# Second attention with two fp32r parts in two row groups, rows moved from SBUF to SBUF, and one unused matmul ahead of each maximum tile

### Which function is being tuned?

```
xn = layer_norm(x, g1, b1)                       # D = 256
q, k, v = (xn @ Wq), (xn @ Wk), (xn @ Wv)        # split in H = 16 heads of dk = 16
scores = einsum('bhqd,bhkd->bhqk', q, k) / sqrt(dk)
attn = softmax(scores, axis=-1)                  # 1024 keys
o = einsum('bhqk,bhkd->bhqd', attn, v) @ Wo
x = x + o
... layer_norm, gate over 8 experts, top 2, experts (256 -> 128 -> 256) on all tokens
```

### Which lines change?

The parts of q and k become two fp32r parts (high and rest) where they were three of bf16. The stack has 3 positions of 16 rows instead of 6 (48 rows, 50 with the shift rows). Keys 0 to 511 lie in partitions 0 to 49, keys 512 to 1023 in 64 to 113, and the queries in both. So each matmul of scores takes 48 or 50 rows, and two that follow one another lie in different row groups. The DRAM tensors are gone: each position of each head is a DMA of its own from SBUF to SBUF, 12 a head, and the shift rows take 4 DMAs where they took 2. The transposed scores have three banks, the weighed values one; turned heads use the banks of the maxima. An unused matmul (128 rows, 512 columns) is put ahead of each `max_tile` of heads 2 to 15. The unused matmuls ahead of the first maximum are 4 instead of 38. Normalising z moves from VectorE to GpSimd.

```diff
-PARTS = 3
-NPOS = 6
+PARTS = 2
+NPOS = 3
+ROWS = 64
+        PART_OF = ((0, 0, 1), (0, 1, 0))
...
-            def load_stack(stack, rows, sems, j):
-                sp.dma_start(stack[0:STACK, j % SLOTS, :], rows[DK * j:DK * j + DK, :, :]
-                             .rearrange("r a s -> (r a) s")).then_inc(sems[j % SLOTS], 16)
+            def load_rows_of(which, g, j, c):
+                stack, loaded_sems = ((q_stack, q_loaded), (k_stack, k_loaded))[which]
+                m, row = j // (NH // K), DK * (j % (NH // K))
+                first = PARTS * (K * c + m)
+                for n in range(NPOS):
+                    to = ROWS * g + DK * n
+                    sp.dma_start(stack[to:to + DK, j % SLOTS, :].bitcast(F32),
+                                 (q_pair, k_pair)[which][row:row + DK, first + PART_OF[which][n], :].bitcast(F32))\
+                        .then_inc(loaded_sems[j % SLOTS], 16)
...
             def load_shift(j):
-                sp.wait_ge(max_read, transposed_step(j))
-                for row, src in ((STACK, neg_hi), (STACK + 1, neg_lo)):
-                    sp.dma_start(q_stack[row:row + 1, j % SLOTS, :].rearrange("o (t p) -> o t p", p=P),
-                                 src[:, j % 2, :]).then_inc(shift_loaded[j % SLOTS], 16)
+                sp.wait_ge(max_read, STEP["maxima", j])
+                for n in range(SHIFT_ROWS):
+                    for g in range(2):
+                        row = ROWS * g + STACK + n
+                        sp.dma_start(q_stack[row:row + 1, j % SLOTS, :].bitcast(F32), negated[:, j % 2, n, :].bitcast(F32))\
+                            .then_inc(shift_loaded[j % SLOTS], 16)
...
+            sp.wait_ge(prepared, 3)
+            sp.wait_ge(rest_done, 1)
             for j in range(SLOTS):
-                load_stack(q_stack, q_dram, q_loaded, j)
...
+                load_keys(j, 0)
+            sp.wait_ge(rest_done, 3)
+            for j in range(SLOTS):
+                load_queries(j)
+            sp.wait_ge(rest_done, 5)
+            for j in range(SLOTS):
+                load_keys(j, 1)
...
                 if j + SLOTS < NH:
                     sp.wait_ge(st_ready, T * (j + 1))
-                    load_stack(q_stack, q_dram, q_loaded, j + SLOTS)
-                    load_stack(k_stack, k_dram, k_loaded, j + SLOTS)
+                    load_queries(j + SLOTS)
+                    for c in range(C):
+                        load_keys(j + SLOTS, c)
...
+                fill(max_bank(step), fills)
+                for g in range(2):
+                    rows = group_rows(g, STACK)
+                    mm = pe.matmul(banks[:, max_bank(step) + g, :], q_stack[rows, slot, P * q:P * q + P],
+                                   k_stack[rows, slot, :], start=True, stop=True)
...
+                n, slot, rows, column = T * j + s, j % SLOTS, group_rows(s % 2, STACK + SHIFT_ROWS), P * (s // 2)
+                if n >= ST_BANKS:
+                    pe.wait_ge(exp_done, n - ST_BANKS + 1)
+                pe.matmul(banks[:, ST + n % ST_BANKS, :], k_stack[rows, slot, column:column + P], q_stack[rows, slot, :],
                           start=True, stop=True).then_inc(st_ready, 1)
...
             for j in range(NH):
+                more = j + 2 < NH
+                for i in range(T // 2):
+                    transposed_scores(j, 2 * i)
+                    transposed_scores(j, 2 * i + 1)
+                    if i == 1 and j + 1 < NH:
+                        transpose_maxima(j + 1)
+                    if i == 3 and j > 0:
                         transpose_head(j - 1)
+                    if more:
+                        max_tile(j + 2, i, 1)
+                    for s in (2 * i - 4, 2 * i - 3):
+                        if s >= 0:
+                            weigh_values(j, s)
+                        elif j > 0:
+                            weigh_values(j - 1, T + s)
```

More of the change, by code:

```diff
@@ L194, in build @@
         squares = sb("squares", [P, 2, D])
-        neg_hi, neg_lo = (flat(squares)[0:TH, n * P:(n + 1) * P].bitcast(BF16)
-                          .rearrange("r (u p) -> r u p", u=2) for n in range(2))
+        negated = flat(squares)[0:TH, :].bitcast(F32R).rearrange("r (u n p) -> r u n p", u=2, n=2)
         ssq = sb("ssq", [P, T, 2])
@@ L325, in build, with unit_pair @@
         AV_BANK = (4, 5, 0, 1)
-        unit_stored = [semaphore(f"unit_stored{n}") for n in range(len(UNITS))]
-        def unit_parts(n):
+        PART_OF = ((0, 0, 1), (0, 1, 0))
+        def unit_pair(n):
             which, m, c, _ = UNITS[n]
-            return (q_parts, k_parts)[which][:, PARTS * m:PARTS * m + PARTS, HALF * c:HALF * c + HALF]
-        ST, PV, LAG = 4, 6, 3
+            first = PARTS * (K * c + m)
+            return (q_pair, k_pair)[which][:, first:first + PARTS, :]
+        ST, ST_BANKS, PV = 4, 3, 7
         DIRECT = 2
-        WO_BANK, LAST_BANK = 2, ((0, 1, 0, 1), (4, 5, 6, 3))
+        WO_BANK, LAST_BANK = 2, ((1, 2, 1, 2), (5, 6, 3, 0))
         GATE_BANK, UP_BANK, DOWN_BANK, FINAL_BANK = 6, (7, 0, 1), (2, 4), (7, 0, 1, 4)
@@ L342, in last_out, with max_bank_turns, max_bank, key_tile @@
             return banks[:, LAST_BANK[n][t], column:column + D]
[L343 to L349, removed]
+        def max_bank_turns():
+            yield from (("tile", 0, q) for q in range(TH))
+            yield "maxima", 0
+            yield from (("tile", 1, q) for q in range(TH))
+            for j in range(NH - 2):
+                yield "tile", j + 2, 0
+                yield "maxima", j + 1
+                yield "tile", j + 2, 1
+                yield "tile", j + 2, 2
+                if j > 0:
+                    yield "head", j - 1
+                yield "tile", j + 2, 3
+            yield from (("maxima", NH - 1), ("head", NH - 3), ("head", NH - 2), ("head", NH - 1))
+        STEP = {turn: n + 1 for n, turn in enumerate(max_bank_turns())}
+        LATE_BANK = {STEP["head", NH - 3]: 3, STEP["head", NH - 2]: 0, STEP["head", NH - 1]: 4}
+        def max_bank(step):
+            return LATE_BANK.get(step, 2 * ((step - 1) % 2))
+        def key_tile(s):
+            return s // 2 + TH * (s % 2)
+        def group_rows(g, many):
+            return slice(ROWS * g, ROWS * g + many)
         xb = a["x"].rearrange("(t p) d -> p t d", p=P)
@@ L356, in _ @@
         def _(sp):
[L357 to L367, removed]
@@ L467, in _ @@
             ln_z.wait_roots(pool, len(own_pairs) - 1)
-            pool.memset(k_stack[STACK:STACK + SHIFT_ROWS, :, :], 1.0).then_inc(prepared, 1)
-            pool.wait_ge(prepared, 2)
+            for g in range(2):
+                pool.memset(k_stack[ROWS * g + 32:ROWS * g + ROWS, :, :].bitcast(F32), 1.0).then_inc(prepared, 1)
+            pool.wait_ge(prepared, 3)
             pool.memset(vh[:, :, :, :], 1.0).then_inc(prepared, 1)
@@ L494, in _ @@
                 head_values(j)
+                if j == 1:
+                    ln_z.wait_roots(pool, PAIRS - 1)
+                    for t in range(TH):
+                        ln_z.normalise(pool, t, z[:, t, :], tok[:, t, :]).then_inc(z_done, 1)
             for g in range(len(own_pairs)):
@@ L656, in copy_o @@
                 if j >= 2:
[L657 to L658 removed]
+                    act.wait_ge(max_ready, STEP["head", j - 2])
+                act.activation(o_out[:, j % 2, :], banks[:, PV, 0:QUARTER], ACT.Copy).then_inc(o_copied, 1)
             def attention_hi(k):
@@ L666, in _ @@
                     exponential(j, kt)
-                    if kt == LAG and j > 0:
+                    if kt == 3 and j > 0:
                         copy_o(j - 1)
@@ L774, in unit_rest @@
                 which, m, c, bank = UNITS[n]
[L775 to L779, removed]
+                dve.wait_ge(unit_hi, n + 1)
+                own = unit_pair(n)
+                dve.scalar_tensor_tensor(out=own[:, 1, :], in0=banks[:, bank, :],
+                                         scalar=1.0 if which else DK ** -0.5, in1=own[:, 0, :].bitcast(F32),
                                          op0=ALU.mult, op1=ALU.subtract).then_inc(rest_done, 1)
@@ L878, in _, with tile_maximum @@
             unit_rest(5)
-            for t in range(TH):
-                ln_z.normalise(dve, t, z[:, t, :], tok[:, t, :]).then_inc(z_done, 1)
-            def tile_maximum(j, q, step):
+            def tile_maximum(j, q):
+                step = STEP["tile", j, q]
                 dve.wait_ge(max_ready, step)
-                dve.tensor_reduce(maxima[:, j % 2, q:q + 1], banks[:, 2 * ((step - 1) % 2):2 * ((step - 1) % 2) + 2, :],
+                dve.tensor_reduce(maxima[:, j % 2, q:q + 1], banks[:, max_bank(step):max_bank(step) + 2, :],
@@ L899, in divide_head @@
             def divide_head(j):
-                turned = banks[:, PV + j % 2, QUARTER:QUARTER + P].rearrange("p (u r) -> p u r", u=TH)
-                dve.wait_ge(o_turned, j + 1)
+                step = STEP["head", j]
```

(80 more changed lines are left out.)

175 lines of the change are left out of this document (67 added, 108 removed).

### What does the profiler show before the change?

How to read it: one execution, slowest core, us unless ns; L and a number is a source line. 1 busy time by engine, 2 the same in 40 slices (tenths; PEclk the granted TensorE clock), 3 DMA queues, 4 the chain that set the end, 5 groups by cost and what they waited for, 6 DMA issues and landing times.

```text
span 330.3 us, 6313 instructions; the slowest of 8 cores (327.6 to 330.3 us)
## 1 busy us (share of the span) xinstructions
PE 308.8 (94%) x2502; PEld 223.2 (68%) x2502; DVE 215.2 (65%) x425; ACT 185.9 (56%) x341; POOL 68.6 (21%) x72
## 2 busy tenths in 40 slices
PE   8979799999999999998999999999999999999980
PEld 4868778989989988977854444444444446578970
DVE  4674835245255784883279888888888873567576
ACT  1537869279468077046204777777677777333440
POOL 2131200910950134143300000000000000010462
PEclk9998979999999999999999999999999999899996
DMA  6930054000001000029740121112111100000001
GB/s 164 261 119 1 13 212 127 2 0 0 2 0 34 0 0 3 1 87 300 210 121 2 39 71 54 39 39 58 52 39 38 38 3 0 2 2 0 0 3 64
DMA packets 15584, 18.16 MB, mean 55 GB/s; under 512 B 1857, under 2 KB 12993, under 8 KB 15554
## 3 DMA queue, kind: packets, MB, share of 16 engines
q1 hardware_dynamic: 15552, 17.75, 18.4%
q10 hardware_dynamic: 2, 0.00, 0.0%
HBM read 12.47 MB, written 5.24 MB: 54 GB/s over the span
## 4 chain that ended last, share of the span: by engine, by line
PE 79%; DVE 11%; ACT 4%; issue 3%; POOL 2%; POOLq 0%; ACTq 0%
PE banks L105 13%; PE banks L106 13%; PE banks L107 13%; PE banks L1324 11%; PE banks L1296 9%; PE banks L1313 8%; PE banks L1230 4%; PE banks L1179 2%; DVE maxima L884 2%; ACT f L519 2%; DVE x_in L99 1%; PE banks L1333 1%; POOL vh L488 1%; PE banks L1185 1%; PE banks L1078 1%
## 5 line engine op out<-in xcount | busy, mean ns | idle before, releaser
L652 ACT ACTIVATE probs<-banks 128x512 f32<-128x512 f32 x128 | 76.0, 598 | 46.3 <-PE banks L1313 42.3
L884 DVE TENSOR_REDUCE maxima<-banks 128x1 f32<-128x1024 f32 x64 | 77.9, 1223 | 21.7 <-PE banks L1296 19.8
L1313 PE MATMUL banks<-q_stack,k_stack 98*128 98x512 bf16 x128 | 48.5, 384 | 0.4 <-ACT probs L652 0.4
L1324 PE MATMUL banks<-probs,vh 128*32 128x128 f32 x1024 | 41.2, 279 | 0.0
L1324 PEld LDWEIGHTS banks<-probs,vh 128*32 128x32 f32 x1024 | 24.1, 109 | 24.7 <-issue 14.3
L1296 PE MATMUL banks<-k_stack,q_stack 96*128 96x512 bf16 x128 | 38.4, 381 | 1.9 <-DVE maxima L884 0.7
L707 DVE TENSOR_TENSOR wide_lo<-f,wide_hi 128x512 fp32r<-128x512 f32 x32 | 24.1, 760 | 22.5 <-ACT wide_hi L512 22.5
L1230 PE MATMUL banks<-wqk_hi 128*128 128x512 f32 x95 | 27.5, 430 | 0.0
L488 POOL COPY vh<-rows_v 128x128 f32<-128x128 f32 x16 | 4.6, 293 | 107.1 <-PE banks L1324 107.1
L519 ACT ACTIVATE f<-banks,columns 128x512 f32<-128x512 f32 x20 | 14.0, 698 | 19.5 <-PE banks L107 15.2
L1313 PEld LDWEIGHTS banks<-q_stack,k_stack 98*128 98x128 bf16 x128 | 13.1, 103 | 17.1 <-issue 8.8
(11 more groups left out here) (215 smaller groups left out, 687.0 us busy)
## 6 DMA issues: line engine op xcount, KB each, us to landing
k_stack<-k_rows SPq DMA_DIRECT2D x16, 192.0 KB, 2.6
k_rows<-k_parts SPq DMA_DIRECT2D x4, 384.0 KB, 3.6
q_stack<-q_rows SPq DMA_DIRECT2D x16, 96.0 KB, 1.9
x_in<-in_x SPq DMA_DIRECT2D x4, 256.0 KB, 5.1
w_raw<-in_W2T SPq DMA_DIRECT2D x1, 1024.0 KB, 9.4
w_raw<-in_W3T SPq DMA_DIRECT2D x1, 1024.0 KB, 12.0
xT_raw<-in_U SPq DMA_DIRECT2D x1, 1024.0 KB, 8.0
qk<-in_U SPq DMA_DIRECT2D x1, 1024.0 KB, 6.6
```

The source lines that it names most:

```text
L652: act.activation(probs[:, n % (2 * T), :], banks[:, ST + n % 2, :], ACT.Exp).then_inc(exp_done, 1)
L884: dve.tensor_reduce(maxima[:, j % 2, q:q + 1], banks[:, 2 * ((step - 1) % 2):2 * ((step - 1) % 2) + 2, :], AX.XY, ALU.max).then_inc(max_re ...
L1313: pe.matmul(banks[:, ST + n % 2, :], k_stack[0:rows, slot, P * kt:P * kt + P], q_stack[0:rows, slot, :], start=True, stop=True).then_inc(s ...
L1324: mm = pe.matmul(banks[VW * u:VW * u + VW, PV + j % 2, 0:QUARTER], vh[:, j % 2, kt, :], probs[:, (T * j + kt) % (2 * T), QUARTER * u:QUART ...
```

### What were the times without the change?

| quantity | value |
|---|---|
| time, median of 3 runs | 332.22 us |
| profiled execution: time, span of its slowest core | 332.05 us, 330.3 us |
| busy in the span: PE, DVE, ACT, POOL | 94%, 65%, 56%, 21% |
| 176 to 270 us, 14 heads: busy PE, DVE, ACT | 92.11, 79.37, 68.85 of 94 us |
| granted TensorE clock there | 1.00 |
| the unit_rest operations of VectorE start at | 140.21, 143.58, 146.81 (two), 153.93, 155.81 us |
| four small VectorE operations of a head, mean | 269, 279, 172, 224 ns |
| `last_head(1)`: 4 products of 16 rows, each in a row group of its own (8 matmul records) | 0.95 us |
| store of `out` and load of a stack's rows: from issue to landing, median | 1.8 us, 1.9 us |

### What was predicted before the run?

TensorE's fixed order bounded the second attention, with SyncE's queue the new limit at 6.7 us a head. 332.2 us less 6 (earlier first tile) and 2 (last four heads) gave 324 us, range 314 to 340.

### Faster or slower?

New time over old: 1.297, so slower.

The changed kernel takes 430.78 us (median of 4 runs, 427.3 to 432.04) against 332.26 us before: ratio 1.297, 95% interval 1.294 to 1.299. It is slower by 98.5 us. In some executions of any kernel the cores of one die have a lower clock and take some per cent longer; where a kernel has executions without that, those are the ones compared. The page of its slowest core, by engines and in 40 slices; the row PEclk is the granted TensorE clock in tenths.

A forecast was written before the change was run, and what follows sets the result against it.

The forecast's parts named there:

- the sum: Whole kernel: 332.2 us before, less 6 us ahead of the second attention and 2 us over its last four heads, 324 us.
- TensorE falls from 6.2 to 5.4 us a head: Second attention: 16 score matmuls at 0.22 us become 8 by overlapping row groups, and four unused ones at 0.23 us come in.
- Twelve loads at about 0.36 us: SyncE's queue, second attention: with four shift rows at 0.60 us, 6.7 us a head, no gain over twelve heads.
- its way to a slower kernel: Every small SBUF-to-SBUF copy costs 0.60 us to issue: 9.6 us a head, 363 us; slower by over 2% had chance 0.20.
- The first tile starts near 160 instead of 166: Ahead of the second attention: without DRAM, loads start at about 141 us, 48 issues at 0.36 follow; 6 us less.
- The 2 us of the last four heads: End of the second attention: the last four heads, free of loads, gain about 2 us.

### Why was the prediction wrong?

The forecast was 324 us, range 314 to 340; the kernel takes 430.8 us against 332.3 before.

**The main cause, which the prediction did not have, is TensorE's clock.** Every term of the sum was taken at the full clock of the kernel before. In the changed kernel the granted clock is 0.50, that is 1.2 instead of 2.4 GHz, through the second attention of its slowest core, and from 200 to 340 us on all eight, and a head takes 12.84 us instead of 6.72: 14 heads x 6.1 us are 86 us of the 98.5, and on the slowest core the eight first maximum tiles, 18 us instead of 10, are most of the rest. The score products with 48 and 50 rows of the array, where there were 96 and 98, cause it: the kernel before with these rows cut (and the exponential's argument scaled by 1/64) takes 421.1 us at the same clock of 0.50, and with 64 or 66 rows, and the same scaling, it takes 336.8 or 332.7 us at 1.00. The changed kernel with 64 rows in each row group, and the same scaling, takes 399.5 to 406.5 us, its clock 0.845 to 0.903 over the span instead of 0.734 to 0.776. The changed kernel with four full-height unused matmuls ahead of each maximum tile, instead of one, is at 1.00 in the heads and takes 406.0 us, 25 us less for 168 matmuls more. Busy time hid it: TensorE is busy 140.00 of 140.00 us from 200 to 340 us at the clock of 0.50. The Trainium skill, in "TensorE: Matmul & The Clock Gate", What's actually happening, says that the default state is throttled and that activity of the engine releases it; by that rule TensorE, so busy, should have its full clock, and this case's trace differs: 100% busy in the profile's sense, with few rows in the score products, stayed at 0.50.

**What makes it fall and what keeps it low are two things.** With the loads of heads 4 to 15 left out and TensorE kept busy ahead of the stage, seven cores of eight ran the same few-row products at 1.00 through the stage, and took 351.3 to 354.3 us; the eighth fell to 0.50 as the first head began and took 418.9 us. In the changed kernel itself the clock of every core went to 0.50 in the idle 10 us ahead of the stage. Two cores stayed there; six rose to 1.00 and fell again, four within 3 us of a wait of 0.81 us for VectorE's maxima and two at a wait of 1.8 us for shift rows (the rows of the query stack that hold the maxima). With TensorE kept busy ahead of the stage and the loads in place, all eight fell too, five at waits of 1.7 to 2.5 us for shift rows and three behind the wait of 0.81 us. So every fall of these kernels with 48 and 50 rows stands behind a wait, and in the heads with their few-row products the clock doesn't come back; but the wait of 0.81 us alone doesn't settle it, since seven cores of eight passed it at 1.00 where the loads were left out, and the kernel before passes the same transition at 1.00 on all cores. What decides between cores stays open. With 64 rows, or with 128, waits for shift rows of up to 3.8 us lower the clock too, but it comes back: by core it is 0.69 to 0.86 on average over the stage with 64 rows and 0.92 to 0.97 with 128. How far each wait counts was not tried one by one, nor where between 50 and 64 rows the change lies. The change of tiling that goes with 64 rows or fewer isn't the reason, since the kernel before keeps its clock with 64.

**"TensorE falls from 6.2 to 5.4 us a head" was wrong even at full clock.** Where the clock was 1.00 and nothing waited for loads, a head of the changed order took 8.22 us, against 6.72 before. The overlap of two row groups is real: at half clock two products in two row groups take 0.72 us from start to start, and 0.85 where both lie in the same rows. But a change between whole-height matmuls and matmuls in a row group costs about 0.2 us, an estimate from these starts: an unused matmul between two pairs in row groups takes 0.43 us, one behind another 0.23, and one between two pairs over all 128 rows 0.22. With that, a pair takes 0.43 us at full clock, no less than two products in sequence before (0.44). So the gain of the overlap went into these changes, and the unused matmuls cost 4 x 0.43 us a head where 4 x 0.23 had been put. The Trainium skill, in "TensorEngine Tiling (Array Packing)", Key Properties, says that changing the tiling mode drains TensorE; the trace agrees, with 0.43 us beside 0.23. The execution at full clock, without those loads, took 356.1 us, 24 us more than before, most of it 14 x 1.5 us of this.

**"Twelve loads at about 0.36 us" was mis-sized.** The prediction priced an issue of the queue's twelve loads a head like a load from DRAM. A copy of 16 rows from SBUF to SBUF took 0.57 us to issue, 0.61 from start to start, like a single shift row, and not 0.31 to 0.42 like a load from DRAM: 9.9 us a head in all with the four shift rows, where 6.7 had been put. The prediction had this price as its way to a slower kernel, and had 363 us for it; that mechanism is there, but it doesn't set the time measured, as TensorE at half clock is slower still (12.84 us). It showed when the score products were over 128 rows and the clock at 1.00 for most of the stage: 386.6 us with the loads, at 10.1 us a head, and 359.9 us without.

**"The first tile starts near 160 instead of 166" failed by the same term.** It started at 165.5 us. The 36 issues ahead of the last keys took 23 us, so the way through DRAM was exchanged for a queue of small copies, and TensorE was idle 10.2 us where it had run unused matmuls. That idle gap alone isn't what holds the clock down: with 52 unused matmuls ahead of the first tile, where there were 4, the clock was 1.00 into the first heads and fell there, and the kernel took 433.1 to 436.1 us. It does cost something: there cores 3, 4 and 5, at 1.00 up to the first heads, took 409.9 to 412.5 us, and no core took less than 414.6 us in any execution of the changed kernel.

**The 2 us of the last four heads**, which need no loads, were not gained, since on the slowest core the clock was 0.50 there too.

### What carries over to other kernels?

Before the row count of matmuls on the critical path is cut, ask what holds TensorE's clock: read the granted clock in every stage, not the busy share, and try the smaller rows alone first (here that one edit cost 89 us). With few rows in the products, a wait of 0.8 to 1.8 us may halve the clock for the rest of the stage; more rows in the same products (64 for 48 and 50) gave back 24 to 31 us, and unused full-height work 25 us. Price a row group by the start-to-start distance across the change of tiling (two products in 0.43 us here, as without row groups), and small copies from SBUF by issues of such copies (0.61 us apart).

### What did the runs show of the hardware that was not expected?

- One instruction stream has two lasting speeds. In the same execution seven cores ran at clock 1.00 (8.22 us a head on core 0) and one at 0.50 (12.83 us a head), for some 160 us, with TensorE 98% and 100% busy, after a transition to the first head that was the same on all eight.
- Matmuls of 48 to 50 rows take as long as those of 96 to 98 (0.60 us for two in either, at full clock), but hold the clock worse. In the kernel before 66 and 64 rows kept it at 1.00 (332.7 and 336.8 us) and 48 to 50 did not (421.1 us).
- Rows that held zeros in the queries and ones in the keys helped too: in the changed kernel, with the rows up to 63 of each row group added so, the clock came back after its falls (0.69 to 0.86 on average over the stage, by core, instead of 0.50).
- The issue of a copy from SBUF to SBUF took 0.57 us for 16 rows of 2 KB and for one row of 2 KB alike, while loads from DRAM into 96 rows took 0.31 to 0.42 us.
- Two fp32r products over 128 rows took 0.56 us from start to start, with weight loads of 0.19 us each; two bf16 products over 96 rows took 0.44 us, with weight loads of 0.10 us each.
